# Second attention with a folded key projection, and a deeper pipeline in the quantised feed-forward

## The chip, the cores and the metric

The kernel runs on one NeuronCore of one Trainium2 chip. The metric is device time in microseconds (us), from one launch, as the median of three runs; lower is better. One execution was also profiled: its rows are times from the first instruction, on the engines PE (TensorE matmuls), PEld (TensorE weight loads), DVE (VectorE), ACT (ScalarE), POOL (GpSimd) and the DMA queue of SP.

## The reference

Two gated layers, each a cross-attention and a feed-forward, on x of 16 batches of 256 tokens with 256 features (cut):

```python
x = x + tanh(g_xattn[0]) * L0_xattn(layernorm(x), ctx, ctx, W_q, W_k, W_v, W_o)   # 16 heads, one shared key/value
x = x + tanh(g_ffn[0])   * L0_ffn(layernorm(x), U1, V1, b1, U2, V2, b2)           # low rank, gelu
x = x + tanh(g_xattn[1]) * L1_xattn(layernorm(x), ctx, Wq, bq, Wk, bk, Wv, bv)
x = x + tanh(g_ffn[1])   * L1_ffn(layernorm(x), w_gate, w_up, w_down)

def L1_xattn(q_in, k_v, Wq, bq, Wk, bk, Wv, bv):          # one head of 256
    q, k, v = q_in @ Wq + bq, k_v @ Wk + bk, k_v @ Wv + bv
    attn = softmax(einsum('bid,bjd->bij', q, k) * 256**-0.5)
    return einsum('bij,bjd->bid', attn, v)

def L1_ffn(x, w_gate, w_up, w_down):                      # inner size 1024
    # weights: scaled by their mean magnitude, rounded, clipped to -1, 0, 1
    # activations: per token scaled to 127 / max|.|, rounded
    return bitlinear(silu(bitlinear(x, w_gate)) * bitlinear(x, w_up), w_down)
```

## The kernel before, in words

x stays in SBUF (`x_all`, 32 tiles of 128 tokens) through four stages, which are four blocks with a barrier between them. Each engine has its own instruction stream, written out by hand and tied to the others by counting semaphores (`wait_ge(sem, nth(n))`), so the order in each engine's stream is fixed. `F32R` operands come in pairs: a high part and a low part, and a product is three matmuls (high by high, high by low, low by high).

- Stage 1 (first block, L308 to L730) is the first attention. The diff leaves its steps alone; only the PSUM tensors become one tensor, and one split of weights instead of three stays in its list.
- Stage 2 (L764 to L927) is the first feed-forward, in 8 chunks of 512 tokens. ScalarE first takes the sums of magnitudes of the gate and down weights (`magnitudes`, L103), and between them copies the high part of the normalised chunk; then it runs eight gelus a chunk (L834). TensorE's `step` (L907) calls `up1`, `down2`, `up2`, `turn` and `down1`. GpSimd quantises the last stage's weights at the end (L784).
- Stage 3 (L958 to L1127) is the second attention, batch by batch, three steps deep (`loop3`, L945). In step b TensorE (L1084) turns x and the context of batch b+2 (`turn`), projects keys of batch b+1 (`rows`, L1099), turns the probabilities of batch b, projects queries (L1110) and values (L1112) of b+1, multiplies probabilities by values of b (L1119), and makes the scores of b+1 (L1126). VectorE (L1020) takes statistics of b+3 (L1023), low parts of x and context of b+2 (L1026, L1028), low parts of keys and queries of b+1 (L1033, L1034, in a helper at L1017), the residual of b (L1039), the negative row maximum of the scores of b+1 (`aneg`, L1043), the bias of the exponential (`abias`, L1045), and, after the exponential, the inverse row sum times the gate (`ainv`, L1048 and L1050). ScalarE makes the high parts, the exponential (L1003) and the copies of values and probabilities. GpSimd normalises batch b+3 (`batch_normalise`, L161: `mve`, `mrs`, `mxc`, `mxn`, and the value bias added to x), and in the last three steps clips the three quantised weights, 128x2048 bfloat16 each (L975).
- Stage 4 (L1172 to L1374) is the quantised feed-forward, tile by tile, with a software pipeline of steps -4 to 33 in a loop of four steps (`loop4`, L1162). It first turns the ternary weights (TensorE L1353; ScalarE L1219 and VectorE L1271 copy the halves). Per tile: VectorE statistics (L1265), GpSimd the root (L1181 to L1186), ScalarE the normalised tile `zxn` (L1247), VectorE its largest magnitude and scale (L1288, L1296, L1304), GpSimd scales and adds a large constant that rounds (L1204) and takes the constant off again into bfloat16 `zxq` (L1211), TensorE turns it (L1343), VectorE copies it (L1282); TensorE multiplies by gate and up weights (L1313), ScalarE silu (L1233, two halves), VectorE the product `zh` (L1277, two halves), its largest magnitude and scale (L1285, L1292, L1300), ScalarE scales and rounds (L1236), GpSimd takes the constant off into bfloat16 `zhq` (L1191), TensorE turns it (L1337), ScalarE copies (L1252), TensorE multiplies by the down weight (L1329), ScalarE scales (L1241), GpSimd adds to x (L1199), SP stores.

Of the kernel before, what the change touches and what calls it, by code (L numbers as in the profile page):

```python
# [27 lines left out]
P = 128  # L28
# [14 lines left out]
def flamingo(nc, x, ctx, g_xattn, g_ffn, Wq0, Wk0, Wv0, Wo0, U1, V1, b1, U2, V2, b2,  # L43
# [11 lines left out]
    with ExitStack() as whole:  # L55
# [6 lines left out]
        bank = [whole.enter_context(nc.psum_tensor(f"bank{i}", [P, 512], F32)) for i in range(8)]  # L62
# [25 lines left out]
        w3 = [tuple(sb(n + part, [P, KD, D], F32R) for part in "HL") for n in ("wq3", "wk3", "wv3")]  # L88
        bqT, bkT = sb("bqT", [P, KD]), sb("bkT", [P, KD])
        gbv = sb("gbv", [P, D])  # L90
# [5 lines left out]
        biases_scaled = sem("biases_scaled")  # L96
        const_done, const_bf16 = sem("const_done"), sem("const_bf16")
# [63 lines left out]
        def batch_normalise(pool, b):  # L161
# [9 lines left out]
            pool.wait_ge(a_xT, nth(b))  # L171
            pool.sem_inc(pool_goes, 1)
# [15 lines left out]
        def flat(w):  # L188
# [9 lines left out]
                  (flat(w3R[i]), flat(w3[i][0]), flat(w3[i][1]), w3_in[i], 16) for i in range(3)]  # L198
# [7 lines left out]
        def low_part(eng, i):  # L206
# [30 lines left out]
        a_k, a_kH, a_kL, a_q, a_qH, a_qL, a_v, a_vb = (counted(n) for n in ("a_k", "a_kH", "a_kL", "a_q", "a_qH", "a_qL", "a_v", "a_vb"))  # L237
        a_s, a_max, a_bias, a_exp, a_inv, a_pT, a_pTs, a_o, a_res = (counted(n) for n in (
            "a_s", "a_max", "a_bias", "a_exp", "a_inv", "a_pT", "a_pTs", "a_o", "a_res"))
        c_in = [sem("c_in0"), sem("c_in1")]  # L240
# [3 lines left out]
        z_stats, z_eps, z_rstd, z_xn, z_max, z_dq, z_qa, z_qb = (counted(n) for n in (  # L244
            "z_stats", "z_eps", "z_rstd", "z_xn", "z_max", "z_dq", "z_qa", "z_qb"))
        z_dq0, z_deq, z_h2, z_nm, z_rd = (counted(n) for n in ("z_dq0", "z_deq", "z_h2", "z_nm", "z_rd"))
# [3 lines left out]
        z_ha, z_hb, z_hT, z_hTs, z_d, z_res = (counted(n) for n in ("z_ha", "z_hb", "z_hT", "z_hTs", "z_d", "z_res"))  # L250
# [493 lines left out]
        fqH, fqL = (sb(n, [P, CH], F32R, p2) for n in ("fqH", "fqL"))  # L744
        x_bank, p_bank, h_bank, qq_bank, y_bank = bank[0:2], bank[2], bank[3:5], bank[5], bank[6:8]
# [18 lines left out]
        with nc.Block() as block:  # L764
# [27 lines left out]
            def _(dve):  # L792
                def step(c0, k):
# [16 lines left out]
                    if inside(c0, k + 1, NC):  # L810
                        c = c0 + k + 1
                        for j in range(KD):
                            dve.wait_ge(f_xTH, nth(KD * c + j + 1))
                            dve.tensor_tensor(fxL[:, j, :], x_bank[j][:, :], fxH[:, j, :].bitcast(F32), ALU.subtract).then_inc(f_xTL, 1)
                        dve.wait_ge(f_pH, nth(c + 1))

                        dve.tensor_tensor(fps[R:2 * R, (k + 1) % 2, :], p_bank[R:2 * R, :], fps[R:2 * R, (k + 1) % 2, :].bitcast(F32),
                                          ALU.subtract).then_inc(f_pL, 1)
                    if isinstance(c0, int) and c0 + k == 0:
# [11 lines left out]
            def _(act):  # L831
# [4 lines left out]
                def step(c0, k):  # L836
# [3 lines left out]
                    for f in range(KF):  # L840
                        if inside(c0, k, NC):
                            gelu(c0 + k, f)
                        if f == 3 and inside(c0, k + 1, NC):
                            for j in range(KD):
                                act.wait_ge(f_xT, nth(c0 + k + 2))
                                act.activation(fxH[:, j, :], x_bank[j][:, :], ACT.Copy).then_inc(f_xTH, 1)
                    if inside(c0, k + 1, NC):
# [9 lines left out]
            def _(pe):  # L857
# [26 lines left out]
                def down2(c, f):  # L884

                    pe.wait_ge(f_gelu, nth(KF * c + f + 2))
                    if f == 0:
                        pe.wait_ge(f_qL, nth(c))
                    for g in (f, f + 1):
# [16 lines left out]

                def step(c0, k):  # L907
                    for f in range(KF):
# [4 lines left out]
                        if f == 1 and inside(c0, k - 1, NC):  # L913
                            if isinstance(c0, int) and c0 + k == 1:
                                pe.wait_ge(t_mean, 1)
                            up2(c0 + k - 1)
                        if f == 2 and inside(c0, k + 1, NC):
                            turn(c0 + k + 1)
                        if f == 7 and inside(c0, k + 1, NC):
                            down1(c0 + k + 1)  # L920
                    if inside(c0, k, NC):
# [479 lines left out]
```

## Time and profile before

| what | value |
|---|---|
| device time, median of 3 runs | 1018.15 us (1014.24 to 1018.35) |
| the profiled execution's own time | 1015.82 us |
| its span, first to last instruction | 1014.0 us |
| busy share of the span: PE, DVE, ACT, POOL | 91%, 63%, 68%, 51% |
| mean granted TensorE clock | 0.974 of full speed |
| stage 1, stage 2 | to about 567, to about 681 us |
| stage 3, stage 4 | to about 847, to the end |

Busy shares are means over stages that have different limits. A row of the timeline gives the start, the duration, the engine, the line, the operation, what it writes and reads with the shape, and how often it was repeated in a row; in brackets stands how long the engine sat idle before it and what ended that. The table by stretches gives the length, the busy time of each engine, the granted clock, the DMA share and GB/s.

### The profile page before, as it was taken

How to read it: one execution, taken by the hardware profiler on the slowest of the kernel's cores; microseconds unless marked ns; L12 is line 12 of the kernel's file. 1: busy time of each engine (PE TensorE's matmuls, PEld its weight loads, DVE VectorE, ACT ScalarE, POOL GpSimd, SP SyncE). 2: the span in 40 equal slices, each digit the busy share in tenths (PEclk: the TensorE clock that was granted, in tenths of full speed). 3: DMA queues.
4: the chain of work that ended last, by engine and by line, in shares of the span. 5: the costliest groups of instructions: out<-in, count | busy, mean ns of one | idle time of the engine just before them, and what ended most of it. 6: DMA issues, size and time to landing. Idle time of an engine off the chain costs nothing. (4 is left out here: it accounts for less than half of the span.)

```text
span 1014.0 us, 24629 instructions
## 1 busy us (share of the span) xinstructions
PE 919.4 (91%) x7058; PEld 709.4 (70%) x7074; DVE 640.9 (63%) x2286; ACT 691.6 (68%) x2008; POOL 522.2 (51%) x992
## 2 busy tenths in 40 slices
PE   4999999999999999999999699988999966777775
PEld 3777787778777877787777455548999964444443
DVE  3566656665666566656656555536666674889994
ACT  4777777777777777777777555555555533899996
POOL 3455345534553455345534412454444572788885
PEclk9999999999999999999999799998999986999999
DMA  8100000000000000040000000001100000000001
GB/s 211 45 23 2 21 21 21 0 21 21 21 0 21 21 21 0 21 140 4 0 1 1 22 1 0 1 1 42 32 22 29 21 1 1 12 31 21 31 31 43
DMA packets 26539, 24.78 MB, mean 24 GB/s; under 512 B 5248, under 2 KB 25856, under 8 KB 26496
## 3 DMA queue, kind: packets, MB, share of 16 engines
q1 hardware_dynamic: 26208, 24.26, 8.0%
q8 instruction: 20, 0.33, 0.1%
q14 instruction: 23, 0.19, 0.1%
q10 hardware_dynamic: 288, 0.00, 0.0%
HBM read 20.06 MB, written 4.19 MB: 24 GB/s over the span
## 5 line engine op out<-in xcount | busy, mean ns | idle before, releaser
L375 POOL TENSOR_SCALAR probs<-probs,rowinv 128x128 f32<-128x128 f32 x256 | 95.2, 372 | 277.9 <-DVE rowinv L535 277.7
L666 PE MATMUL bank<-ident,probs 128*128 128x128 f32 x768 | 127.0, 275 | 2.8 <-POOL probs L376 2.8
L447 ACT ACTIVATE probs<-probs,negmax 128x256 f32<-128x256 f32 x256 | 127.0, 496 | 0.0
L376 POOL TENSOR_SCALAR probs<-probs,rowinv 128x256 f32<-128x256 f32 x256 | 122.4, 478 | 0.0
L656 PE MATMUL bank<-k_sb,q_sb 64*128 64x128 f32 (+1 forms) x1024 | 119.5, 352 | 0.5 <-DVE negmax L529 0.4
L527 DVE CUSTOM_DVE_ANT_0 probs<-bank,mask 128x128 f32<-128x128 f32 x256 | 73.9, 289 | 65.2 <-PE bank L656 58.6
L679 PE MATMUL bank<-probsT,v_sb 128*64 128x256 f32 (+1 forms) x1024 | 111.5, 338 | 1.3 <-DVE oL L510 1.3
L445 ACT ACTIVATE probs<-probs,negmax 128x128 f32<-128x128 f32 x256 | 100.6, 393 | 12.8 <-DVE negmax L529 12.4
L529 DVE CUSTOM_DVE_ANT_0 probs<-bank,mask 128x256 f32<-128x256 f32 x256 | 107.5, 420 | 0.2 <-issue 0.2
L679 PEld LDWEIGHTS bank<-probsT,v_sb 128*64 128x64 f32 x1024 | 62.3, 136 | 61.7 <-issue 35.7
L456 ACT ACTIVATE oH<-bank 128x256 fp32r<-128x256 f32 x128 | 49.2, 384 | 75.7 <-PE bank L679 74.2
L666 PEld LDWEIGHTS bank<-ident,probs 128*128 128x128 f32 x768 | 90.1, 141 | 5.3 <-POOL probs L376 4.2
L539 DVE COPY probsT<-bank 128x384 f32<-128x384 f32 x128 | 70.8, 553 | 23.9 <-PE bank L666 22.3
L693 PE MATMUL bank<-WoH,oH 128*128 128x256 f32 x256 | 85.2, 333 | 0.0
L641 PE MATMUL bank<-xTH,WqH 128*128 128x256 f32 x256 | 83.8, 327 | 0.5 <-ACT q_sb L439 0.5
L656 PEld LDWEIGHTS bank<-k_sb,q_sb 64*128 64x128 f32 x1024 | 67.7, 188 | 22.1 <-issue 21.8
L535 DVE RECIPROCAL rowinv<-rowsum 128x4 f32<-128x4 f32 x128 | 22.8, 178 | 90.2 <-ACT probs L447 90.2
L641 PE MATMUL bank<-xTL,WqH 128*128 128x256 f32 x256 | 72.9, 285 | 0.0
L641 PE MATMUL bank<-xTH,WqL 128*128 128x256 f32 x256 | 72.7, 284 | 0.0
L693 PE MATMUL bank<-WoH,oL 128*128 128x256 f32 x256 | 71.8, 281 | 0.0
L693 PE MATMUL bank<-WoL,oH 128*128 128x256 f32 x256 | 71.6, 280 | 0.0
L693 PEld LDWEIGHTS bank<-WoH,oH 128*128 128x128 f32 x256 | 47.9, 187 | 22.0 <-issue 21.8
(230 smaller groups left out, 2611.0 us busy)
## 6 DMA issues: line engine op xcount, KB each, us to landing
x_all<-in_x_dram SPq DMA_DIRECT2D x16, 256.0 KB, 2.8
ctx_sb<-in_ctx_dram SPq DMA_DIRECT2D x16, 256.0 KB, 3.0
ctx<-in_ctx_dram SPq DMA_DIRECT2D x16, 256.0 KB, 2.7
out_dram<-x_all SPq DMA_DIRECT2D x16, 256.0 KB, 2.1
raw<-in_L_xattn_W_q_dram SPq DMA_DIRECT2D x1, 1024.0 KB, 8.3
raw<-in_L_xattn_W_o_dram SPq DMA_DIRECT2D x1, 1024.0 KB, 11.5
raw<-in_L_ffn_w_gate_dram SPq DMA_DIRECT2D x1, 1024.0 KB, 7.0
raw<-in_L_ffn_w_up_dram SPq DMA_DIRECT2D x1, 1024.0 KB, 9.7
```

The costliest lines, as they stand in the source:

```text
L375: pool.tensor_scalar(probs[:, r, 0:P], probs[:, r, 0:P], rowinv[:, r, 0:1], 1.0, ALU.mult, ALU.mult)
L376: pool.tensor_scalar(probs[:, r, P:BLK], probs[:, r, P:BLK], rowinv[:, r, 1:2], 1.0, ALU.mult, ALU.mult).then_inc(norm_done, 1)
L445: act.activation(probs[:, r, 0:P], probs[:, r, 0:P], ACT.Exp, bias=negmax[:, r, 0:1], scale=-1.0, accum_out=rowsum[:, r, 0:1])
L447: act.activation(probs[:, r, P:BLK], probs[:, r, P:BLK], ACT.Exp, bias=negmax[:, r, 1:2], scale=-1.0, accum_out=rowsum[:, r, 1:2]).then_in ...
L527: dve.tensor_tensor_reduce(probs[:, r, 0:P], s_bank[h][:, 0:P], mask[:, P:2 * P], -1.0, -MASKED * 10, ALU.add, ALU.min, negmax[:, r, 0:1])
L529: dve.tensor_tensor_reduce(probs[:, r, P:BLK], s_bank[h][:, P:BLK], mask[:, :], -1.0, -MASKED * 10, ALU.add, ALU.min, negmax[:, r, 1:2]).t ...
L539: dve.tensor_copy(probsT[:, p % 2, 0, :], pT_bank[0][:, 0:BLK]).then_inc(pT_even, 1)
L641: i = pe.matmul(q_bank[:, 0:SEQ], w[:, k, cols], c[:, par, k, :], start=(n == 0), stop=(n == 3 * KD - 1))
L656: i = pe.matmul(s_bank[h][:, t * P:t * P + (t + 1) * P], q_sb[rows, p % 2, t * P:(t + 1) * P], k_sb[rows, par, 0:(t + 1) * P], start=True, ...
L666: i = pe.transpose(pT_bank[h][:, n * P:(n + 1) * P], probs[:, r, c:c + P], ident[:, :])
L679: i = pe.matmul(o_bank[h * DK:(h + 1) * DK, t * P:SEQ], v_sb[:, par, t * DK:(t + 1) * DK], probsT[:, p % 2, h, t * SEQ:t * SEQ + SEQ - t * ...
L693: i = pe.matmul(wo_bank[:, t * D:(t + 1) * D], o[:, p % 2, t * P:(t + 1) * P], w[:, j, :], start=(j == 0 and n == 0), stop=(j == PAIRS - 1 ...
```

## The change

Three things.

1. Stage 3's key projection goes. The query and key weights are folded into one, `wqk` = Wq times Wk transposed, and the scores become (x wqk + `keyT`) times the context, where `keyT` is Wk times bq; the context's high and low parts stand where the keys' stood. What the key bias adds to a row of scores is a product of the normalised token with `rowW` and a constant `rowC`; VectorE makes it (`au`, `ausc`), last in its step, and takes it out of and into the bias of the exponential. The scores get two banks. The gate moves from `ainv` to the copy of the values. VectorE's residual and `ainv` move one step later.
2. The folding is done in stage 2, in the step before the first chunk: TensorE turns both weights and multiplies them; ScalarE and VectorE copy and split. The splits of the three weights leave stage 3; that of the value weight is made in stage 2.
3. Stage 4 is unrolled (steps -5 to 34) and one step deeper. GpSimd normalises (two instructions of 128x256) instead of ScalarE. GpSimd's two subtractions of the rounding constant go: TensorE turns the float32 tiles, and ScalarE takes the constant off while it copies them out of PSUM. Silu and the product `zh` handle two banks with one instruction each; ScalarE, not VectorE, copies the turned x.

The diff, cut:

```diff
@@ stage 2, ScalarE and VectorE, in the step before chunk 0
+                    if isinstance(c0, int) and c0 + k == -1:
+                        act.wait_ge(u_T, 1)
+                        act.activation(flat(wqT), y_bank[0][:, :], ACT.Copy).then_inc(u_qT, 1)
                     if inside(c0, k + 1, NC):
                         act.wait_ge(f_p, nth(c0 + k + 2))
                         act.activation(fps[:, (k + 1) % 2, :], p_bank[:, :], ACT.Copy).then_inc(f_pH, 1)
                     if isinstance(c0, int) and c0 + k == -1:
+                        act.wait_ge(u_mm, 1)
+                        act.activation(flat(wqkH), qq_bank[:, :], ACT.Copy).then_inc(u_high, 1)
+                        high_part(act, THIRD)
                         magnitudes(act, 2, ternary[2])
...
+                        if isinstance(c, int) and c == 0:
+                            dve.wait_ge(u_T, 2)
+                            dve.tensor_copy(flat(wkT), y_bank[1][:, :]).then_inc(u_kT, 1)
+                            for j in range(KD):
+                                i = dve.tensor_copy(bkB[:, j, :], bkT[:, j:j + 1].to_broadcast([P, P]))
+                            i.then_inc(u_kT, 1)
@@ stage 2, TensorE: turn_weights() after turn(0), fold_weights() after down1(0)
+                def fold_weights():
+                    pe.wait_ge(u_qT, 1)
+                    pe.wait_ge(u_kT, 2)
+                    for m in range(KD):
+                        for j in range(KD):
+                            i = pe.matmul(qq_bank[:, m * D:(m + 1) * D], wqT[:, j, m * P:(m + 1) * P], wkT[:, j, :],
+                                          start=(j == 0), stop=(j == KD - 1))
+                    i.then_inc(u_mm, 1)
+                    for j in range(KD):
+                        pe.matmul(y_bank[0][:, 0:D], bkB[:, j, :], wqT[:, j, :], start=(j == 0), stop=(j == KD - 1))
...
@@ stage 3, VectorE
                     if inside(b0, k + 3, NB) and not done_before(b0, k + 3):
                         batch_stats(dve, b + 3)
+                    if inside(b0, k - 1, NB):
...
+                        for t in range(TB):
+                            dve.scalar_tensor_tensor(out=x_all[:, (b - 1) * TB + t, :], in0=o_b[:, t * D:(t + 1) * D], scalar=ainv[:, t:t + 1],
+                                                     in1=x_all[:, (b - 1) * TB + t, :], op0=ALU.mult, op1=ALU.add).then_inc(a_res, 1)
+                    if inside(b0, k, NB):
...
+                        dve.reciprocal(ainv[:, :], asum[:, :]).then_inc(a_inv, 1)
                     if inside(b0, k + 2, NB):
                         dve.wait_ge(a_xTH, nth(b + 3))
                         low(axL[:, par, :, :], halves(xT_b), axH[:, par, :, :], a_xTL)
                         dve.wait_ge(a_cTH, nth(b + 3))
                         low(acL[:, par, :, :], halves(cT_b), acH[:, par, :, :], a_cTL)
...
                     if inside(b0, k + 1, NB):
-                        low_biased(KD * (b + 1), a_kH, akL, k_b, bkT, akH, a_kL)
-                        low_biased(KD * (b + 1), a_qH, aqL, q_b, bqT, aqH, a_qL)
+                        low_biased(KD * (b + 1), a_qH, aqL, q_b, keyT, aqH, a_qL)
                     if inside(b0, k + 1, NB):
                         dve.wait_ge(a_s, nth(b + 2))
+                        dve.tensor_reduce(aneg[:, :], halves(s_bank3[1 - par]), AXX, ALU.max, negate=True).then_inc(a_max, 1)
...
+                        dve.tensor_tensor(anm[:, :], aneg[:, :], au[:, 1 - par, :], ALU.subtract).then_inc(a_max, 1)
+                        dve.wait_ge(a_max, nth(2 * (b + 2)))
+                        dve.scalar_tensor_tensor(out=abias[:, :], in0=anm[:, :], scalar=SCALE, in1=ausc[:, 1 - par, :],
+                                                 op0=ALU.mult, op1=ALU.add).then_inc(a_bias, 1)
+                    if inside(b0, k + 3, NB):
+                        dve.wait_ge(m_xn, nth(b + 4))
+                        dve.wait_ge(a_u, nth(TB * (b + 3)))
+                        for t in range(TB):
+                            dve.scalar_tensor_tensor(out=adot[:, t, :], in0=mxn[:, t, :], scalar=1.0, in1=rowW[:, :], op0=ALU.mult,
+                                                     op1=ALU.mult, accum_out=au[:, 1 - par, t:t + 1]).then_inc(a_u, 1)
+                        dve.wait_ge(a_u, nth(TB * (b + 4)))
+                        dve.tensor_scalar(au[:, 1 - par, :], au[:, 1 - par, :], rowC[:, 0:1], None, ALU.add).then_inc(a_row, 1)
+                        dve.wait_ge(a_row, nth(2 * (b + 3) + 1))
+                        dve.tensor_scalar(ausc[:, 1 - par, :], au[:, 1 - par, :], SCALE, None, ALU.mult).then_inc(a_row, 1)
@@ stage 3, TensorE: turn, turn, queries by (wqkH, wqkL), turned probabilities of b, values, then
+                    if inside(b0, k + 1, NB):
+                        pe.wait_ge(a_qL, nth(KD * (b + 2)))
+                        pe.wait_ge(a_exp, nth(TB * b))
+                        by_token(s_bank3[nxt], aqH, aqL, acH[:, nxt, :, :], acL[:, nxt, :, :], a_s)
                     if inside(b0, k, NB):
...
@@ stage 4, GpSimd, per step i
+                    n = i + 3
+                    if tile(n):
...
+                        pool.tensor_scalar(zxn[:, n % 4, :], zxn[:, n % 4, :], col(zsc, n), ROUND, ALU.mult, ALU.add).then_inc(z_xq, 1)
...
+                    n = i + 5
+                    if tile(n):
...
+                        pool.tensor_scalar(zxn[:, n % 4, :], x_all[:, n, :], zrs[:, 0:1], 0.0, ALU.mult, ALU.add).then_inc(z_xm, 1)
+                        pool.tensor_scalar(znm[:, :], zmv[:, n % 2, 0:1], zrs[:, 0:1], -1.0, ALU.mult, ALU.mult).then_inc(z_nm, 1)
...
+                        pool.tensor_scalar(zxn[:, n % 4, :], zxn[:, n % 4, :], znm[:, 0:1], 1.0, ALU.add, ALU.mult).then_inc(z_xn, 1)
...
@@ stage 4, VectorE, per step i: statistics of i+5, then the scale of i+4, then the product of i+1 and its scale
+                        dve.scalar_tensor_tensor(out=zh[:, n % 2, :].rearrange("p (h m) -> p h m", h=2), in0=u_banks,
+                                                 scalar=zdeq[:, n % 3, 1:2], in1=zg[:, :, :], op0=ALU.mult, op1=ALU.mult).then_inc(z_h2, 1)
...
```

## Rows read from the trace of the kernel before

**Rows 1.** Table by stretches: loops of stages 3 and 4 (columns as above).
```profile
697.00:810.00 113.00, 113.00 (x884) 109.84 (x881) 76.26 (x208) 60.34 (x156) 54.74 (x65) 1.00 0.10 28
...
860.00:1000.00 140.00, 106.18 (x759) 63.76 (x773) 125.30 (x332) 126.50 (x180) 118.80 (x264) 0.98 0.07 25
```
**Rows 2.** Timeline, TensorE, stage 3: key projection, turn that follows, probabilities by values.
```profile
802.22 0.36 PE L1068 MATMUL bank<-acH,wk3H 128*128 128x256 f32 x1
...
803.71 0.60 PE L1105 MATMUL bank<-ident,ap 128*128 128x128 f32 x4
...
806.97 1.89 PE L1119 MATMUL bank<-av,apT 128*128 128x256 f32 x8
```
**Rows 3.** Timeline, VectorE, one batch of stage 3.
```profile
758.12 0.69 DVE L1043 TENSOR_REDUCE aneg<-bank 128x2 f32<-128x512 f32 x1 [0.36 <-PE bank L1079]
758.85 0.17 DVE L1045 TENSOR_SCALAR abias<-aneg 128x2 f32<-128x2 f32 x1
...
760.79 0.75 DVE L155 BATCH_NORM_STATS2 mst<-x_all 128x6 f32 x2 [0.26 <-DVE ainv L1050]
...
761.78 0.66 DVE L1012 TENSOR_TENSOR axL<-bank,axH 128x512 fp32r<-128x512 f32 x1
...
762.96 0.87 DVE L1017 SCALAR_TENSOR_TENSOR akL<-bank,bkT,akH 128x256 fp32r<-128x256 f32 x2
...
765.46 0.88 DVE L1039 SCALAR_TENSOR_TENSOR x_all<-bank,ainv,x_all 128x256 f32 x2 [0.85 <-PE bank L1119]
766.81 0.69 DVE L1043 TENSOR_REDUCE aneg<-bank 128x2 f32<-128x512 f32 x1 [0.48 <-PE bank L1079]
```
**Rows 4.** Timeline, VectorE, first batch of stage 3: low parts, then maximum.
```profile
694.25 0.88 DVE L1017 SCALAR_TENSOR_TENSOR aqL<-bank,bqT,aqH 128x256 fp32r<-128x256 f32 x2 [0.52 <-ACT aqH L997]
696.93 0.69 DVE L1043 TENSOR_REDUCE aneg<-bank 128x2 f32<-128x512 f32 x1 [1.80 <-PE bank L1079]
```
**Rows 5.** Timeline, VectorE, end of stage 3.
```profile
811.04 6.14 DVE L1045 TENSOR_SCALAR abias<-aneg 128x2 f32<-128x2 f32 x1
...
818.47 5.76 DVE L1050 TENSOR_SCALAR ainv<-ainv,gates 128x2 f32<-128x2 f32 x1
...
846.31 0.88 DVE L1039 SCALAR_TENSOR_TENSOR x_all<-bank,ainv,x_all 128x256 f32<-128x256 f32 x2 [4.85 <-PE bank L1119]
```
**Rows 6.** Timeline, GpSimd, start of stage 3 and the first clip.
```profile
685.43 1.50 POOL L173 TENSOR_TENSOR mxn<-mxc,mrs 128x512 f32<-128x512 f32 x1 [0.17 <-POOL mxc L168]
...
810.08 7.08 POOL L975 TENSOR_SCALAR wgQ<-wgQ 128x2048 bf16<-128x2048 bf16 x1
```
**Rows 7.** Timeline, VectorE, start of stage 3.
```profile
685.95 1.53 DVE L209 TENSOR_TENSOR wk3L<-wk3R,wk3H 128x512 fp32r<-128x512 f32 x1
```
**Rows 8.** Timeline, ScalarE, start of stage 2.
```profile
574.98 1.90 ACT L106 ACTIVATE wdQ<-raw 128x2048 bf16<-128x2048 f32 x1
...
578.28 1.26 ACT L834 ACTIVATE fh<-bank,b1T 128x512 f32<-128x512 f32 x2
```
**Rows 9.** Timeline, GpSimd, one tile of stage 4.
```profile
905.32 0.48 POOL L1204 TENSOR_SCALAR zxn<-zxn,zsc 128x256 f32<-128x256 f32 x1
...
907.76 1.04 POOL L1191 TENSOR_SCALAR zhq<-zh 128x1024 bf16<-128x1024 f32 x1
...
909.84 0.48 POOL L1204 TENSOR_SCALAR zxn<-zxn,zsc 128x256 f32<-128x256 f32 x1
```
**Rows 10.** Timeline, VectorE, stage 4: start, first and last product.
```profile
853.07 0.42 DVE L1265 BATCH_NORM_STATS2 zst<-x_all 128x6 f32<-128x256 f32 x1
...
854.26 0.16 DVE L1304 RECIPROCAL zsc<-zdq 128x1 f32<-128x1 f32 x1
...
859.99 1.60 DVE L1277 SCALAR_TENSOR_TENSOR zh<-bank,zdeq,zg 128x512 f32<-128x512 f32 x2 [1.58 <-PE bank L1313]
...
1000.39 1.41 DVE L1277 SCALAR_TENSOR_TENSOR zh<-bank,zdeq,zg 128x512 f32<-128x512 f32 x2 [0.98 <-PE bank L1313]
...
1003.28 0.16 DVE L1300 RECIPROCAL zhsc<-zhdq 128x1 f32<-128x1 f32 x1
```

More of the change, by code:

```diff
@@ L60, in sem @@
             return whole.enter_context(nc.semaphore(name))
-        bank = [whole.enter_context(nc.psum_tensor(f"bank{i}", [P, 512], F32)) for i in range(8)]
+        banks = whole.enter_context(nc.psum_tensor("banks", [P, 8, 512], F32))
+        bank = [banks[:, i, :] for i in range(8)]
         x_all = sb("x_all", [P, NT, D])
@@ L197, in flamingo @@
                   (V2R[:, :], V2H[:, :], V2L[:, :], w2_in[2], 32)] + [
[L198 removed]
+                  (flat(w3R[2]), flat(wv3H), flat(wv3L), w3_in[2], 16)]
         WKV, WQ, WO, SECOND, THIRD = 0, 1, 2, 3, 6
@@ L1253, in _, with step @@
                 act.activation(warm[:, :], gates[:, 0:1], ACT.Silu)
                 act.wait_ge(t_rnd, 1)
-                loop4(act, step)
+                for w in range(3):
+                    half_weight(w)
+                loop4(step)
             @block.vector
             def _(dve):
-                def step(i0, k):
-                    i = i0 + k
-                    four, three, two, one = (inside(i0, k + n, NT) for n in (4, 3, 2, 1))
-                    par = k % 2
-                    if four:
-                        dve.wait_ge(z_nm, nth(i + 4))
-                        dve.bn_stats(zst6[:, :], x_all[:, i + 4, :])
+                def step(i):
+                    n = i + 5
+                    if tile(n):
+                        dve.wait_ge(z_nm, nth(n - 1))
+                        dve.wait_ge(z_stats, nth(n))
+                        dve.bn_stats(zst6[:, :], x_all[:, n, :])
@@ new lines, in step @@
+                    n = i + 2
+                    if tile(n):
+                        pe.wait_ge(z_xq, nth(n + 1))
+                        pe.wait_ge(z_xTs, nth(n))
+                        for j in range(KD):
+                            m = pe.transpose(xq_bank[:, j * P:(j + 1) * P], zxn[:, n % 4, j * P:(j + 1) * P], ident[:, :])
+                        m.then_inc(z_xT, 1)
+                    n = i - 1
+                    if tile(n):
+                        pe.wait_ge(z_hq, nth(n + 1))
+                        pe.wait_ge(z_hTs, nth(n))
+                        for j in range(KF):
+                            m = pe.transpose(hT_banks[:, j // 4, (j % 4) * P:(j % 4 + 1) * P], zh[:, n % 2, j * P:(j + 1) * P], ident[:, :])
+                        m.then_inc(z_hT, 1)
@@ new lines, in step @@
+                    n = i + 1
+                    if tile(n):
+                        pe.wait_ge(z_h2, nth(n))
+                        wide(u_banks, n, WuT, z_u)
+                    n = i - 2
+                    if tile(n):
+                        pe.wait_ge(z_hTs, nth(n + 1))
+                        pe.wait_ge(z_zd, nth(n))
+                        for j in range(KF):
+                            m = pe.matmul(d_bank[:, 0:D], zhT[:, n % 2, j, :], WdT[:, j, :], start=(j == 0), stop=(j == KF - 1))
+                        m.then_inc(z_d, 1)
```

388 lines of the change are left out of this document (184 added, 204 removed).

## The prediction

> **What bounds the kernel now.** I read the table by stretches first, then the timeline of each engine over one period of each stage. Stage 1 is left alone, so it is a constant. In the loop of stage 3 TensorE is busy 113.00 of 113 us, at the full 2.4 GHz, and no other engine over 77 [rows 1]: TensorE paces it, one batch in 766.81 - 758.12 = 8.69 us [rows 3]. In stage 4 TensorE has 106 of 140 us and three engines stand near 120 [rows 1]. Its tiles come every (1000.39 - 859.99) / 31 = 4.53 us [rows 10], and GpSimd's own round takes 909.84 - 905.32 = 4.52 [rows 9]: GpSimd paces it. At the end of stage 3 two VectorE instructions on 128x2 numbers take 6.14 and 5.76 us instead of 0.17 [rows 3, 5]; the first begins 0.96 us after GpSimd's first clip and ends with it, at 817.2 [rows 5, 6]. So VectorE stands behind the three clips (7.08 us each, back to back), and TensorE behind VectorE.
>
> **The change part by part.** The sum is made against the profiled execution's 1015.82 us and carried to the median, which is 2.33 higher.
>
> *Folding, in stage 2: +2.8.* It lies before the first gelu, where ScalarE is the path: magnitudes at 574.98, gelu at 578.28 [rows 8]. New on that path: ScalarE waits for four float32 matmuls of 256 columns behind the first chunk's `down1`, 1.89 us at full clock [rows 2], twice that at half, less some 0.6 in which it copies `fps`; then two copies of 512 columns at 0.63, half a gelu pair [rows 8]. That is 1.3 + 1.26 = 2.6 to 4.4; I take 2.8, since TensorE will have run for three us by then. Six one-column products follow on TensorE (no row; between nothing and 0.47 each, a 256-column one), beside magnitudes and table load. The weight turning before `down1` lies in TensorE's wait for the split chunk. Bounds +1 to +6.
>
> *Start of stage 3: -1.5.* The key projection of the first batch goes (803.71 - 802.22 = 1.49 us [rows 2]); three splits leave VectorE (one took 1.53 [rows 7]), and two batches' row products come there (1.2 each, below). I let the VectorE parts cancel. Bounds -3 to +1.
>
> *Loop of stage 3: -5.3.* TensorE sheds 1.49 of 8.69, so it alone would allow 7.2. But VectorE's stream is in order: it makes the low parts of the queries of batch b+1, TensorE the scores from them, and VectorE's next instruction takes their maximum. So everything that VectorE does between a maximum and the next low parts, plus the scores, lies end to end. In the old trace that ring had slack, which shows as the 0.85 and 0.48 us that VectorE sat idle before the residual and the maximum [rows 3]. The new ring:
> - maximum to the next instruction 0.73 [rows 3];
> - `anm` 0.21, `abias` 0.17 (the 128x2 duration, and 0.04 where one waits for the one before [rows 3]);
> - two row products of 256 columns with both inputs in SBUF: no row. Not below half a 512-column `axL`, 0.33; not above half a residual pair, 0.44 [rows 3]. I take 0.38 and 0.04 of wait: 0.80;
> - `au` and `ausc` 0.21 each, 0.42; the gap ahead of the statistics 0.26;
> - statistics to low parts 761.78 - 760.79 = 0.99;
> - residual 0.88 and its wait 0.04; inverse 0.21;
> - low parts of x and context 762.96 - 761.78 = 1.18; of the queries 0.87 (the keys' row) [rows 3];
> - to the next maximum, over the scores, 696.93 - 695.13 = 1.80 [rows 4].
>
> That is 8.56; at four or five of these hand-overs nothing is waited for, and there the next starts 0.07 before the recorded end, as at `axL` (0.66 long, two in 1.18): 8.25. ScalarE's high parts of the queries end before VectorE comes to them, and the residual's wait is covered (probabilities by values end 1.5 us after the scores). Gain 0.44 over twelve batches, 5.3; TensorE then idles about one us in 8.25. Bounds: 7.95 with the low prices, 9.3 if each of the five small instructions costs a 0.26 gap instead of 0.04 and the products 0.44.
>
> *End of stage 3: +4.* From the first clip to the end of the last residual it is 847.19 - 810.08 = 37.1 us now [rows 5, 6]. VectorE's low-part splits of 512 columns with both inputs in SBUF waited for a GpSimd instruction too: 1.53 us where the one-SBUF-input `axL` of that size takes 0.66, beside a GpSimd `mxn` that had begun 0.5 earlier [rows 3, 6, 7]. The new `anm`, the new form of `abias` and the row products have both inputs in SBUF. As now, the maximum's follower comes about 0.9 us after the first clip begins. Then `anm` waits for clip 1, `abias`, which needs `anm`, for clip 2, the row products of the last batch for clip 3: 21.2 us. From there 1.2 for products, `au` and `ausc`, 3.2 for VectorE's part of the next step, 1.8 to the next maximum, and about 14 for the last two batches (scores, projections, value products and two exponentials with nothing beside them; an estimate from rows 2 and 4): 41.2, so +4. The Trainium skill ("SBUF — State Buffer", section "Who interferes with whom") states that a VectorE instruction with two SBUF inputs cannot run beside a GpSimd one that reads SBUF, and that the later one waits for the whole of the other. By that rule the two 128x2 instructions wait as well, and the sum is the one above; rows alone show it at 512 columns. Without it the sum is rival 1's.
>
> *Stage 4: -5.3.* GpSimd sheds `zhq` (1.04) and `zxq` (of `zxn`'s size, 0.48) and gets two instructions like `zxn` and one wait of about 0.25 (estimate): 4.52 - 1.52 + 0.96 + 0.25 = 4.21 [rows 9]. VectorE: statistics through the scale of x 854.42 - 853.07 = 1.35; product through the scale of h 1003.44 - 1000.39 = 3.05, less 0.13 for one instruction instead of two (estimate); 4.27, less the overlaps 4.2 [rows 10]. Two engines at one pace; I take 4.28, and 0.25 over 31 tiles is 7.7. TensorE's ten turns a tile become float32, at most 0.15 each (0.60 for four [rows 2]); with 106.18 / 31 = 3.4 busy now, that is under 4.1 even if half of them come on top. ScalarE gets less. Before the first product GpSimd must now pass four normalised tiles, not three, at some 3.1 each (its 4.21 less the part for h), and VectorE's second statistics still stand behind the weight copies at 853.07: 853.07 + 0.6 + 3 x 3.1 + 0.6 = 863.5 against 859.99, +3.5. At the end the last tile no longer passes `zhq`, -1.1. Bounds -10 to +3.
>
> Sum: 2.8 - 1.5 - 5.3 + 4.0 - 5.3 = -5.3; 1010.5 for a profiled execution, **1012.8** for the median.
>
> **The rivals.** About 0.5%, 5 us, is what a measurement of this kernel can tell from no change.
> 1. *Only the 128x2 tensor_scalars wait for clips*, as the rows of before show; `au` and `ausc` of the last batch, two waits instead of three. Stage 3 ends 7 us earlier: **1005.8**. For: no row shows a small two-input instruction waiting. Against: the 1.53 us split. Chance 0.18.
> 2. *GpSimd goes on pacing stage 4 at 4.53*, its new chain of dependent instructions costing what the subtractions did: +7.7, **1020.5**. For: each dependent pair on GpSimd costs a wait that no row prices well. Against: some 1.5 us of its 4.52 go. 0.12.
> 3. *VectorE's ring becomes slower than TensorE was*, the other side. Place: between a batch's maximum and the next low parts. Price: at 9.3 us a batch, 12 x 1.05 = 12.6 more than forecast: **1025.4**. It decides from 8.25 + 5.3 / 12 = 8.7 on (no gain left), and the kernel is slower by over 0.5% from 9.1. For: loop ends and five small dependent instructions. Against: 0.04 at the one such pair in the loop's rows. 0.17.
> 4. *TensorE still paces stage 3*, at 7.2: 12 x 1.05 less: **1000.2**. It needs VectorE's ring a whole us shorter than its rows. 0.05.
>
> **How the numbers follow.** The forecast has 0.48; its own range is 1006 to 1020. It lies at the bound of "faster" (1013.1), so half of it counts there: 0.26 + 0.18 + 0.05 is about 0.50 for faster. The other half and rival 2 give 0.34 for the same; rival 3, less a little, 0.16 for slower. The range 1000 to 1024 leaves out the lower half of rival 4, the upper half of rival 3, and the extremes of the clips.
>
> **What would show it.** Stage 2: first gelu 2.8 us later than its place now. Stage 3: maxima every 8.25, TensorE idle before the scores with VectorE's low parts as the releaser; at 7.2 with TensorE busy throughout, rival 4; at over 8.7, rival 3. Its end: `anm`, `abias` and a row product of some 6 to 7 us each; long `au` and `ausc` instead, rival 1. Stage 4: products every 4.28, the first some 16 us into the stage; 4.5, rival 2. I am wrong as a whole if a granted clock of under 0.9 stands in the loop of stage 3 or 4, or if the unrolled stage waits for its instructions, of which the trace of before shows nothing.

## The result, and the profile after

The changed kernel takes 999.5 us (median of 4 runs, 998.15 to 999.79) where the kernel before took 1017.42 on the same chip (also 4 runs, the three of the table above among them): a ratio of 0.9827, 95% interval 0.9803 to 0.9851. The forecast was 1012.8 with a range of 1000 to 1024; the time lies half a microsecond below that range. The sign was right, the size was a third of what came.

The two profiled executions have spans of 1014.0 and 997.6 us. Cut at the same events they give this account:

| part | forecast | before | after | change |
|---|---|---|---|---|
| to the end of stage 1 (last residual's start) | 0 | 566.63 | 566.96 | +0.3 |
| stage 2 | +2.8 | 115.03 | 118.39 | +3.4 |
| start of stage 3, to the first maximum | -1.5 | 15.27 | 14.00 | -1.3 |
| 13 batches, first to 14th maximum | -5.3 | 113.39 | 109.44 | -3.9 |
| end of stage 3, from there to the end of the last residual | +4.0 | 36.87 | 32.90 | -4.0 |
| stage 4 to the first product | +3.5 | 12.80 | 14.76 | +2.0 |
| 31 products on | -7.7 | 140.40 | 128.45 | -11.9 |
| from the last product to the end | -1.1 | 13.61 | 12.70 | -0.9 |
| sum | -5.3 | 1014.0 | 997.6 | -16.4 |

Two lines carry the miss: the end of stage 3 (8 us) and the products of stage 4 (4.2 us).

First the table by stretches, changed kernel: loop of stage 3, end of stage 3, start of stage 4, products.

```profile
699.35:808.79 109.44, 97.28 (x721) 91.12 (x720) 79.03 (x258) 50.67 (x130) 54.79 (x67) 1.00 0.10 29
808.79:841.69 32.90, 20.55 (x124) 17.86 (x122) 21.88 (x32) 8.92 (x24) 21.14 (x3) 0.90 0.00 0
841.69:856.45 14.76, 8.65 (x65) 4.93 (x66) 7.58 (x27) 6.00 (x8) 10.15 (x28) 0.77 0.00 1
856.45:984.00 127.55, 115.92 (x751) 76.32 (x765) 118.87 (x263) 114.74 (x148) 101.49 (x255) 1.00 0.08 28
```

Against [rows 1]: TensorE is no longer busy throughout in the loop of stage 3 (97 of 109 us), and in stage 4 VectorE, TensorE and ScalarE now stand close together, with VectorE ahead.

VectorE and GpSimd at the end of stage 3 (timeline, changed kernel), which answer to [rows 5, 6]:

```profile
808.79 0.69 DVE L1110 TENSOR_REDUCE aneg<-banks 128x2 f32<-128x512 f32 x1 [1.79 <-PE banks L1154]
809.59 3.66 DVE L1113 TENSOR_TENSOR anm<-aneg,au 128x2 f32<-128x2 f32 x1
813.29 0.16 DVE L1115 SCALAR_TENSOR_TENSOR abias<-anm,ausc 128x2 f32<-128x2 f32 x1
813.46 0.42 DVE L1121 SCALAR_TENSOR_TENSOR adot<-mxn,rowW 128x256 f32<-128x256 f32 x1
...
814.28 1.57 DVE L1124 TENSOR_SCALAR au<-au,rowC 128x2 f32<-128x2 f32 x1
815.88 7.02 DVE L1126 TENSOR_SCALAR ausc<-au 128x2 f32<-128x2 f32 x1
```

```profile
808.74 7.08 POOL L1046 TENSOR_SCALAR wgQ<-wgQ 128x2048 bf16<-128x2048 bf16 x1
815.81 7.07 POOL L1046 TENSOR_SCALAR wuQ<-wuQ 128x2048 bf16<-128x2048 bf16 x1
822.86 7.07 POOL L1046 TENSOR_SCALAR wdQ<-wdQ 128x2048 bf16<-128x2048 bf16 x1
```

Read the two fences together. `anm` was let go at 813.25, in the middle of clip 1, 4.51 us after its start; `abias` and both row products then ran beside the rest of that clip at their usual 0.16 and 0.42. `au` ended with clip 1 (815.85), `ausc` with clip 2 (822.90). So the two tensor_scalars, which read one SBUF tensor, waited to a clip's end, and the instructions that read two did not. One SBUF tensor alone does not make an instruction wait: in the kernel before, 1.1 us into its second clip, the reciprocal ahead of the long `ainv` of [rows 5] took its usual 0.17.

```profile
818.27 0.17 DVE L1048 RECIPROCAL ainv<-asum 128x2 f32<-128x2 f32 x1 [1.09 <-ACT ap L1003]
```

Stage 4, GpSimd early and late (timeline; one line a tile, the first instruction after VectorE's statistics):

```profile
860.17 0.19 POOL L1260 TENSOR_SCALAR zve<-zmv 128x1 f32<-128x1 f32 x1 [0.45 <-DVE zmv L1335]
...
864.32 0.19 POOL L1260 TENSOR_SCALAR zve<-zmv 128x1 f32<-128x1 f32 x1 [0.64 <-DVE zmv L1335]
...
949.77 0.19 POOL L1260 TENSOR_SCALAR zve<-zmv 128x1 f32<-128x1 f32 x1
...
954.04 0.19 POOL L1260 TENSOR_SCALAR zve<-zmv 128x1 f32<-128x1 f32 x1
```

Early, GpSimd waits for VectorE and the period is 4.15; late, it waits for nobody but itself and the period is 4.27. The 31 distances between products say the same: fourteen of 4.15 to 4.16, one of 4.19, thirteen of 4.28 to 4.29, then 2.93, 3.74 and 3.69 when the tiles run out at the front of the pipeline.

### The profile page after: what moved, and what is told of

The parts are those of the page before. It is cut to its first block and busy times, and to the rows that moved or that the text cites. A ratio compares the mean times of both kernels' runs of the same rounds, so it can differ in the third digit from the quotient of the medians.

```text
span 997.6 us, 23713 instructions
## 1 busy us (share of the span) xinstructions
PE 915.9 (92%) x6898; PEld 703.7 (71%) x6914; DVE 640.1 (64%) x2291; ACT 667.4 (67%) x1944; POOL 508.4 (51%) x992
## 3 DMA queue, kind: packets, MB, share of 16 engines
HBM read 20.06 MB, written 4.19 MB: 24 GB/s over the span
## 5 line engine op out<-in xcount | busy, mean ns | idle before, releaser
L674 PE MATMUL banks<-ident,probs 128*128 128x128 f32 x768 | 126.8, 274 | 2.8 <-POOL probs L384 2.8
L664 PE MATMUL banks<-k_sb,q_sb 64*128 64x128 f32 (+1 forms) x1024 | 119.8, 353 | 0.3 <-DVE negmax L537 0.2
L535 DVE CUSTOM_DVE_ANT_0 probs<-banks,mask 128x128 f32<-128x128 f32 x256 | 74.0, 289 | 65.5 <-PE banks L664 59.0
L687 PE MATMUL banks<-probsT,v_sb 128*64 128x256 f32 (+1 forms) x1024 | 111.5, 339 | 1.3 <-DVE oL L518 1.3
L453 ACT ACTIVATE probs<-probs,negmax 128x128 f32<-128x128 f32 x256 | 100.4, 392 | 13.1 <-DVE negmax L537 12.8
L537 DVE CUSTOM_DVE_ANT_0 probs<-banks,mask 128x256 f32<-128x256 f32 x256 | 107.5, 420 | 0.2 <-issue 0.2
L674 PEld LDWEIGHTS banks<-ident,probs 128*128 128x128 f32 x768 | 89.9, 141 | 5.4 <-POOL probs L384 4.3
L701 PE MATMUL banks<-WoH,oH 128*128 128x256 f32 x256 | 85.4, 334 | 0.0
L649 PE MATMUL banks<-xTH,WqH 128*128 128x256 f32 x256 | 83.9, 328 | 0.5 <-ACT q_sb L447 0.5
L649 PE MATMUL banks<-xTL,WqH 128*128 128x256 f32 x256 | 73.2, 286 | 0.0
L649 PE MATMUL banks<-xTH,WqL 128*128 128x256 f32 x256 | 72.8, 284 | 0.0
```

The source lines that it names most:

```text
L453: act.activation(probs[:, r, 0:P], probs[:, r, 0:P], ACT.Exp, bias=negmax[:, r, 0:1], scale=-1.0, accum_out=rowsum[:, r, 0:1])
L535: dve.tensor_tensor_reduce(probs[:, r, 0:P], s_bank[h][:, 0:P], mask[:, P:2 * P], -1.0, -MASKED * 10, ALU.add, ALU.min, negmax[:, r, 0:1])
L537: dve.tensor_tensor_reduce(probs[:, r, P:BLK], s_bank[h][:, P:BLK], mask[:, :], -1.0, -MASKED * 10, ALU.add, ALU.min, negmax[:, r, 1:2]).t ...
L649: i = pe.matmul(q_bank[:, 0:SEQ], w[:, k, cols], c[:, par, k, :], start=(n == 0), stop=(n == 3 * KD - 1))
L664: i = pe.matmul(s_bank[h][:, t * P:t * P + (t + 1) * P], q_sb[rows, p % 2, t * P:(t + 1) * P], k_sb[rows, par, 0:(t + 1) * P], start=True, ...
L674: i = pe.transpose(pT_bank[h][:, n * P:(n + 1) * P], probs[:, r, c:c + P], ident[:, :])
```

## The experiments

Each run is compared with runs of the kernel before on the same chip, which had medians of 1015.6 to 1016.0 us. "After" is the changed kernel, 999.5. Edits are shown shortened.

**One redesign at a time.** The first kernel is the changed one with the whole block of stage 4 from before, the second the kernel before with the new block (and its one PSUM tensor).

> Stages 2 and 3 of the changed kernel, with stage 4 (feed-forward) as it was before. Theory (the two redesigns do not touch one another): everything up to the end of stage 3 as in the changed kernel, its last residual at about 841.7 us, stage 4 as before with 166.8 us: 1017.4 - 5.5 = 1011.9 us, a ratio of 0.9946. Rival (the later start of the new stage 4 or the earlier end of the new stage 3 moves work from one stage into the other): the sum of this run's gain and that of the next differs from 17.9 us by over 3.

Measured: 1009.01 us, ratio 0.9934 (0.9909 to 0.9958).

> Stages 1 to 3 as before, stage 4 of the changed kernel. Theory: products every 4.15 us with VectorE busy throughout, stage 4 in 155.9 us instead of 166.8: 1017.4 - 10.9 = 1006.5 us, a ratio of 0.9893; this redesign alone carries two thirds of the gain. Rival (the later stage profits from the folding, for instance through buffers or the order in which the clips end): about 1012 us.

Measured: 1007.16 us, ratio 0.9918 (0.9894 to 0.9943). The time is what the theory said, but its pace of 4.15 held for twelve products only; then they came every 4.28 to 4.30, twice 4.57. In the profiled executions the two gain 6.1 and 8.7 us of span, together 14.8 of 16.4: separable within the 3 us allowed. Of the 1.6 us between, 2.4 lie in the 31 products (141.9 us instead of 140.4 with the old block, 129.3 instead of 128.5 with the new one), less 1.3 by which stage 1, which no edit touches, differed from run to run.

One thing depends on the stage ahead: the fill of stage 4, from the end of stage 3 to the first product. With the old stage 3 ahead of it the new fill takes 863.23 - 846.37 = 16.9 us, with the new one 14.8; the old fill takes 12.8 and 852.44 - 841.82 = 10.6. It is 2.1 us either way, so it cancels in the sum of the two gains. TensorE's weight turning shows why (timeline; first row with the old stage 3, second the changed kernel):

```profile
846.68 1.87 PE L1345 MATMUL banks<-ident,wgQ 128*128 128x128 bf16 x16 [1.33 <-PEq L959]
```

```profile
842.01 1.05 PE L1416 MATMUL banks<-ident,wgQ 128*128 128x128 bf16 x16 [1.29 <-PEq L1029]
```

The granted clock there is 0.50 and 1.00, that is 1.2 and 2.4 GHz. In the kernel before, the end of stage 3 already ran at 0.50 (843 to 847 us):

```profile
841.05 0.65 PE L1105 MATMUL bank<-ident,ap 128*128 128x128 f32 x4 [2.04 <-ACT ap L1003]
842.39 3.78 PE L1119 MATMUL bank<-av,apT 128*128 128x256 f32 x8 [0.69 <-ACT apT L993]
```

Waiting for these products, idle times included, is the 4.85 us of VectorE in [rows 5]. In the changed kernel the idle times are 0.57 and 0.69, the same products take 1.99, and the last stretch, 838 to 841.7, has 1.00. So about 2.1 us of stage 4's account belongs to how stage 3 ends. The idle time alone does not decide it: in the kernel before with two-input forms (below) it is 2.03 and 0.69, yet the products take 3.42 and the weight turns run at 1.00, in 1.05 us. What set the clock there stays open.

**Row products out.** `adot`, `au`, `ausc` and `anm` leave VectorE's step:

```diff
-dve.tensor_tensor(anm, aneg, au, subtract)
-dve.scalar_tensor_tensor(out=abias, in0=anm, scalar=SCALE, in1=ausc, op0=mult, op1=add)
+dve.tensor_scalar(abias, aneg, SCALE, None, mult)
-dve.scalar_tensor_tensor(out=adot[:, t], in0=mxn[:, t], in1=rowW, ..., accum_out=au[:, t])   # twice
-dve.tensor_scalar(au, au, rowC, None, add)
-dve.tensor_scalar(ausc, au, SCALE, None, mult)
```

> The changed kernel without the row products in stage 3: no adot, au, ausc and anm; abias is the negated maximum times the scale in one tensor_scalar, as before. (The term of a row is the same for all scores of a row, so it cancels in the softmax.) The folded weights and the row vector of stage 2 are still made. Theory A (VectorE's own instructions between a maximum and the next low parts set the 8.42 us per batch): some 1.6 us leave the ring, TensorE then paces at its own 7.2 to 7.5, so 13 batches are 12 to 15 us shorter, TensorE is never idle before the scores, and at the end of stage 3 au's 1.57 and ausc's 7.02 go while abias waits about 6 for clip 1 where anm waited 3.66: about 6 us. Together 980 us. Theory B (the hand-overs between VectorE, TensorE and ScalarE pace the loop, not VectorE's sum): the loop stays above 8 us a batch, and 988 to 993 us come out.

Measured: 985.43 us, ratio 0.9709 (0.9686 to 0.9733); between the two theories in sum, but the stretches separate them.

```profile
696.64:794.78 98.14, 97.02 (x721) 91.10 (x720) 63.48 (x167) 50.69 (x130) 55.53 (x66) 1.00 0.11 33
794.78:828.10 33.32, 22.37 (x124) 19.63 (x122) 19.63 (x23) 8.82 (x24) 20.38 (x3) 0.85 0.00 0
```

Thirteen batches take 98.14 us instead of 109.44, and TensorE is busy for 97.02 of them: 7.55 a batch, TensorE's pace. Theory A holds, and the ring of VectorE's own instructions was what set 8.42. The end of stage 3, however, gained nothing (33.3 against 32.9): `au` and `ausc` no longer wait, but now two biases do.

```profile
795.51 5.58 DVE L1111 TENSOR_SCALAR abias<-aneg 128x2 f32<-128x2 f32 x1
...
808.57 6.62 DVE L1111 TENSOR_SCALAR abias<-aneg 128x2 f32<-128x2 f32 x1
```

They end with clips 1 and 3 (which began at 793.98 and 808.09 there).

**The form of the waiting instruction.** The same two instructions on 128x2 numbers, with a second SBUF operand:

```diff
-dve.tensor_scalar(au, au, rowC, None, add)
+dve.tensor_tensor(au, au, rowC.to_broadcast([P, TB]), add)
-dve.tensor_scalar(ausc, au, SCALE, None, mult)
+dve.scalar_tensor_tensor(out=ausc, in0=au, scalar=-2 * SCALE, in1=half, op0=mult, op1=mult)
```

> The changed kernel with au and ausc of the same 128x2 numbers written with two operands in SBUF each (a tensor_tensor with the row constant, a scalar_tensor_tensor with a constant tile) instead of as tensor_scalars. Theory A (the form decides: a VectorE instruction with two inputs in SBUF waits only through a first part of a GpSimd clip, as anm did, which was let go 4.5 us into the 7.08 of clip 1, and abias and the row products ran in the rest of it; a tensor_scalar waits to the clip's end): au and ausc of the last batch take 0.2 each inside clip 1, and stage 3 ends some 7 us earlier, 992 us. Theory B (whatever small VectorE instruction asks while a clip runs waits to its end, and anm's early release was chance): au and ausc still take about 1.6 and 7 us, 999.5 us. In the loop neither expects a change of over 0.1 us a batch.

Measured: 990.46 us, ratio 0.9753 (0.9731 to 0.9774). The profiled execution is 8.3 us shorter than that of the changed kernel: 6.5 at the end of stage 3 (26.4 us instead of 32.9), 0.8 in the 13 batches, and 1.1 in stage 2, where nothing was changed.

```profile
807.74 3.66 DVE L1113 TENSOR_TENSOR anm<-aneg,au 128x2 f32<-128x2 f32 x1
...
812.42 0.16 DVE L1124 TENSOR_TENSOR au<-au,rowC 128x2 f32<-128x2 f32 x1
812.62 0.16 DVE L1126 SCALAR_TENSOR_TENSOR ausc<-au,half 128x2 f32<-128x2 f32 x1
```

Clip 1 ran from 806.89 to 813.97 there: `anm` was again let go 4.51 us after its start, and `au` and `ausc` ran inside it. Theory A. (`half` holds -0.5, so `ausc` is the same number.)

**Shorter clips.** Each clip as eight instructions of 256 columns:

```diff
-pool.tensor_scalar(w, w, -1.0, 1.0, max, min)
+for c in range(8): pool.tensor_scalar(w[:, 256*c:256*(c+1)], ..., -1.0, 1.0, max, min)
```

> The changed kernel with each of the three GpSimd clips of 128x2048 numbers issued as eight of 128x256. Theory A (a VectorE instruction that needs what a running GpSimd instruction holds waits for that one instruction, and is served before GpSimd's next): anm, au and ausc of the last full batch wait under 1 us each instead of 3.66, 1.57 and 7.02, together some 10 us less; the rest of the way to stage 4 is as in the run with two-input au and ausc, whose stage 3 ended 8.3 us earlier. 989 to 992 us. Theory B (GpSimd, with instructions back to back, keeps what it holds from one to the next): VectorE waits as before, 998 to 1001 us.

Measured: 992.24 us, ratio 0.9765 (0.9745 to 0.9786). `anm` takes 0.16, `abias` 0.40, `au` 0.31, `ausc` 0.17, and stage 3 ends 21.2 us after the 14th maximum instead of 32.9.

```profile
810.26 0.40 DVE L1118 SCALAR_TENSOR_TENSOR abias<-anm,ausc 128x2 f32<-128x2 f32 x1
...
811.39 0.31 DVE L1127 TENSOR_SCALAR au<-au,rowC 128x2 f32<-128x2 f32 x1
811.73 0.17 DVE L1129 TENSOR_SCALAR ausc<-au 128x2 f32<-128x2 f32 x1
```

```profile
809.21 8.27 POOL L1048 TENSOR_SCALAR wgQ<-wgQ 128x256 bf16<-128x256 bf16 x8
```

The waits are as short as theory A said, but not by its reason: VectorE was not served between two pieces. The eight pieces of 1.06 us begin 1.03 apart, the third at 811.28. `au` ended 0.42 us after that, and `ausc` ran inside that same piece; `abias` ended 0.41 us into the second. So beside a piece the tensor_scalar was let go as early as the two-input form; that it waits to GpSimd's end is shown for whole clips only. About half of the gain is given back, since the clips now end at 833.9, after stage 3, and stage 4 waits (its fill takes 20.6 us instead of 14.8):

```profile
834.33 0.43 DVE L1336 BATCH_NORM_STATS2 zst<-x_all 128x6 f32<-128x256 f32 x1 [3.88 <-PEq L1029]
```

**The same edit in the kernel before.** Its `abias` and gated `ainv`, the two long rows of [rows 5], with two SBUF operands:

> The kernel before, with its two 128x2 tensor_scalars of stage 3 (the bias, and the inverse sum times its gate) written with both operands in SBUF, and nothing else changed. Theory A (a clip holds a VectorE instruction with two SBUF inputs for its first 4.4 us only, a tensor_scalar for all of its 7.08): the bias at the end of stage 3 ends 4.4 us after the first clip's start instead of 7.1, the gated inverse then runs in the rest of that clip, with 0.2 instead of 5.76; stage 3 ends 2.7 + 5.5 = 8 us earlier than 36.9 us after its last full batch's maximum: 1016 - 8 = 1008 us. So waits of this size were already in the kernel before and have nothing to do with the folding. Theory B (each waits for a whole clip whatever its form): no change, 1016 us. In the loop, where TensorE paces, neither expects anything.

Measured: 1006.94 us, ratio 0.9942 (0.9915 to 0.9968). Its ten runs scatter from 1005.1 to 1014.4, which the one profile (1006.56) does not explain; the ratio counts them all. In that profile stage 3's end takes 29.5 us instead of 36.9, and the fill of stage 4 another 2.1 less (10.7 instead of 12.8).

```profile
811.12 3.44 DVE L1045 SCALAR_TENSOR_TENSOR abias<-aneg,half 128x2 f32<-128x2 f32 x1
...
815.86 0.16 DVE L1050 TENSOR_TENSOR ainv<-ainv,gates 128x2 f32<-128x2 f32 x1
...
824.52 4.15 DVE L1050 TENSOR_TENSOR ainv<-ainv,gates 128x2 f32<-128x2 f32 x1
```

The clips began at 810.06, 817.12 and 824.17: the first wait ends 4.50 us into its clip, the last one too (828.67). Theory A, at the place that it named. Waits of this size were in the kernel before; the change altered which instructions meet the clips.

**Who paces stage 4.** One more instruction a tile, once on VectorE (a second `tensor_reduce` of `zxn`), once on GpSimd (a second `tensor_scalar` of `x_all` times `zrs`), each into a scratch tile.

> The changed kernel with one more VectorE instruction per tile of stage 4, a second absolute maximum over the normalised tile (0.39 us in the profile, into numbers that nobody reads). Theory A (VectorE alone paces stage 4, back to back in 4.15 us): 4.15 + 0.36 = 4.51 us a tile, 32 tiles, +11.5 us: 1011 us. Theory B (a chain through GpSimd, ScalarE and VectorE paces it, and VectorE's lack of gaps is chance): under half of that, below 1005 us.

Measured: 1005.66 us, ratio 0.9898 (0.9878 to 0.9919).

> The changed kernel with one more GpSimd instruction per tile of stage 4, a second product of the tile with its inverse deviation (128x256, 0.48 us, into numbers that nobody reads). Theory A (GpSimd has room: 3.3 us of its own work in 4.15): nothing in the loop; the fill before the first product grows by about 4 x 0.48 = 2 us: 1000 to 1002 us. Theory B (GpSimd's chain of dependent instructions is as long as VectorE's period, as the prediction had it with 4.21 against 4.2): 0.4 to 0.5 us a tile, 1013 to 1016 us.

Measured: 1009.4 us, ratio 0.9939 (0.9917 to 0.9961).

Both theories of both runs missed: each instruction cost something, neither its full price. The products explain it. With more on VectorE they come every 4.48 us for the first 27 tiles (4.16 + 0.32); with more on GpSimd every 4.15 for six tiles and, after one of 4.56, every 4.74 (4.28 + 0.46), VectorE now waiting for GpSimd in every tile:

```profile
917.19 0.42 DVE L1345 TENSOR_REDUCE zamax<-zxn 128x1 f32<-128x256 f32 x1 [0.46 <-POOL zxn L1273]
```

So there are two paces, VectorE's 4.16 and GpSimd's 4.28, and GpSimd starts with a lead. Its round is complete only when its addition to x joins, after five products, at 875.41 in the changed kernel; until then, once the products run, it waits for VectorE in every tile.

```profile
875.41 0.72 POOL L1282 TENSOR_TENSOR x_all<-x_all,zd 128x256 f32<-128x256 f32 x1
```

At that point its normalised tile is ready 1.30 us before VectorE reads it. The lead shrinks by 0.12 to 0.13 a tile, is gone ten tiles later, and the period becomes 4.28. With more on GpSimd the lead is 0.84 there, shrinks by 0.59, and is gone in two tiles. That gives the 14 products in one run and the six in the other. GpSimd's 3.3 busy us of 4.15, on which I had built the first theory for GpSimd, are not its round: it also waits 0.23 and 0.19 for its own results in each tile, and its instructions don't follow without gaps.

**A version that beats both.** No row products, and the scale of the scores (1/16, exact in binary) put into the folded weights, so that the negated maximum is itself the bias:

```diff
-act.activation(wqT, y_bank[0], Copy)
+act.activation(wqT, y_bank[0], Copy, scale=1/16)      # keyT likewise
-act.activation(ap_, s_bank3, Exp, bias=abias, scale=SCALE, accum_out=asum)
+act.activation(ap_, s_bank3, Exp, bias=aneg, scale=1.0, accum_out=asum)
```

> The changed kernel without row products, and with the scale of the scores (1/16) in the folded weights and the key vector, so that the negated maximum is itself the exponential's bias: no anm, abias, adot, au or ausc, and no row vector in stage 2. Theory (the clips cost time only through VectorE's small instructions on SBUF alone): no VectorE instruction waits for a clip; the loop goes at TensorE's 7.55 us a batch as in the run without row products, and the end of stage 3, 33.3 us from the last full batch's maximum there, shrinks by the 5.6 and 6.6 us of the two waiting biases to about 21 us, after which the weight turns wait a little for the third clip: 985.4 - 11 = 974 us. Rival (the three clips themselves, 21.2 us back to back, then hold the start of stage 4, or the exponentials wait for something else): 980 us or more.

Measured: 973.34 us, ratio 0.9577 (0.9557 to 0.9598). No VectorE instruction waits for a clip, and stage 3's end takes 20.4 us. The third clip ends at 816.27 and the last residual at 816.64, so here the clips and the attention end together, and more cannot be had from this side alone.

Then GpSimd's normalisation in stage 4 in one instruction instead of three:

```diff
-pool.tensor_scalar(zxn, x_all, zrs, 0.0, mult, add)
-pool.tensor_scalar(znm, mean, zrs, -1.0, mult, mult)
-pool.tensor_scalar(zxn, zxn, znm, 1.0, add, mult)
+pool.tensor_scalar(zxn, x_all, mean, zrs, subtract, mult)
```

> The run without biases, with GpSimd's normalisation of a tile in stage 4 in one instruction, (x minus mean) times inverse deviation, instead of a product, a small product and a sum that waits for both: some 0.95 us less of GpSimd's round. Theory A (two engines pace stage 4 in turn: VectorE at 4.16 us a tile while GpSimd's lead lasts, then GpSimd at its own 4.28): all tiles but the last come every 4.16, 14 times 0.12 = 1.7 us less, and the fill before the first product, where GpSimd passes tile after tile in 3.35 us, shortens by 3 to 4 us: 968 to 969 us against 973.3. Theory B (the 4.28 of the second half come from something else, such as the residual's turn on ScalarE or TensorE): the change of period stays and only the fill shortens, 970 us.

Measured: 968.71 us, ratio 0.9540 (0.9517 to 0.9564), the fastest. 27 distances of 4.15 to 4.16 and no change of period before the tiles run out: theory A of the pace holds. The fill got only 0.6 us shorter, because the one instruction takes 1.22 us, not 0.48. Of the rest, 2.2 us are the products (126.2 instead of 128.5); the profiled execution is also 3.1 us ahead at its first maximum, where nothing was changed, so the whole 4.6 us is not the edit's.

## Why the prediction was half right

*Folding in stage 2: right.* +3.4 against +2.8, inside its bounds. From the last residual of stage 1 to the first gelu it is 14.5 us instead of 11.7 in the profiled execution, and 13.5 in four of the experiments. The first chunk's `down1`, ahead of the folding, runs at a granted clock of 0.50 in the one and, in the run with two-input `au` and `ausc`, one of those four, at 0.94: its six matmuls of 512 columns start mostly 0.43 or 0.23 us apart. The prediction named both levels for the fold itself and took nearly the low end because of the time for which TensorE would have run by then. That reason was not borne out: in the profiled execution the fold's first four matmul records still start 0.43 us apart, as at 0.50, the later ones 0.22. So the size came out, but not by that reason: at the first gelu it was 2.9 us there and 1.8 in the four.

*Start of stage 3: right* (-1.3 against -1.5).

*Loop of stage 3: right in mechanism.* TensorE is idle before the scores with VectorE's `aqL` as the releaser, as the prediction said would show:

```profile
790.40 0.39 PE L1154 MATMUL banks<-acH,aqH 128*128 128x256 f32 x1 [0.81 <-DVE aqL L1083]
```

The ring is 8.30 to 8.40 in straight steps against 8.25, 9.2 where the loop wraps. TensorE's own pace was put at 7.2; without VectorE's ring it is 7.55. That did not matter, since it was not the bound.

*End of stage 3: wrong, by 8 us.* The step that failed is "`anm` waits for clip 1, `abias`, which needs `anm`, for clip 2, the row products of the last batch for clip 3: 21.2 us". What happened took 815.88 + 7.02 - 808.74 = 14.2 us: one part of a clip, then the ends of clips 1 and 2. What came after the waits took 18.8 us where the forecast had 20.2 (its terms add up to 41.4, not 41.2). The prediction took the 1.53 us split of [rows 7] as a wait for the whole of a GpSimd instruction, and carried this to every instruction with two SBUF inputs. Beside `mxn` that reading was good: the split ended 0.55 us after `mxn` [rows 6, 7]. It did not carry over to a clip: in four places the runs show 4.50 us out of 7.08, and free running in the remainder. The Trainium skill ("SBUF — State Buffer", section "Who interferes with whom") says that a VectorE instruction with two SBUF inputs contends with a GpSimd instruction that reads SBUF, counts `tensor_scalar` among those that can contend, and calls the shared pair of ports an exclusive lock; the prediction read it so. Here the tensor_scalars agree with it beside a whole clip (seven waits before, after and without row products, each to a clip's end, up to 7.02 us), but not beside a piece (0.42 of 1.06), and the two-input form does not (4.50 of 7.08); the measurement decides. Why VectorE is let go when it is stays open: no run here shows it. Rival 1, whose waiting instructions were `au` and `ausc`, was nearer: it put stage 3's end 7 us below the forecast, though `anm`, which it left free, waited 3.66.

*Stage 4, products: wrong by 4.2 us, a size.* That the forecast's 4.28 is GpSimd's pace to the digit is luck: its own sums gave 4.21 for GpSimd and 4.2 for VectorE (measured 4.28 and 4.16), and nothing in it derives the 4.28. The step that was mis-sized is "I take 4.28" for all 31 distances. What it left out is that a pace becomes the period only when the lead is used up: VectorE's 4.16 held for the first 14 tiles (1.7 us), and the last three distances were 10.4 us instead of 12.8 because work at the front of the pipeline had ended (2.5 us).

*Fill of stage 4: +2.0 against +3.5.* Alone the new fill costs +4.1, and 2.1 come back from TensorE's clock after the shorter end of stage 3.

The range failed because its lower end was rival 4's 1000.2, one thing going otherwise at a time. Rival 1 (-7) together with the lower bound of stage 4 (-10 instead of -5.3) would have given 1001.1, and here both gains came.

## What to carry to other kernels

Before a long GpSimd instruction is set beside VectorE work, list VectorE's small instructions on SBUF alone that fall into it, and look at their form: here two 128x2 tensor_scalars cost some 7 us. Rewriting them took that away; splitting the long one did too, but gave about half back; and leaving the row products out and folding the scale into a weight left nothing to wait. When two engines have nearly the same round, find both rounds and the lead of the slower one; the distances between one tile's event and the next show the hand-over at a glance. Work that cancels in a softmax is worth looking for: removing it made the loop TensorE's again.

## What the runs showed unexpectedly

- A VectorE instruction with two SBUF inputs is held by a GpSimd clip of 128x2048 bfloat16 for its first 4.50 us only, while a tensor_scalar on the same 128x2 numbers is held for all 7.08 and a reciprocal not at all (0.17). Beside pieces of 128x256 (1.06 us) both forms are let go after 0.4.
- On GpSimd a tensor_scalar of 128x256 with one operand taken per partition takes 0.48 us, with two 1.22. (The second also subtracts where the first adds; which of the two costs was not tried apart.)
- How stage 3 ended went with TensorE's granted clock at the start of stage 4 (0.50 or 1.00), worth 2.1 us; another 1.1 us varied from run to run in stage 2 for the same instructions.
